# Residual reload by thirds, one more expert split by ScalarE and VectorE, and the gathers regrouped, in a fused transformer layer with mixture of experts

### What is the reference?

```python
h = patch_embedding(x)                    # 16 images, 36 patches + class token, layer norms, positions
h = concatenate([h, txt], axis=1)         # 16 x 69 tokens of 256 numbers, T = 1104
h = h + attention(layernorm(h), wq, wk, wv)         # per image, rotary tables
n = layernorm(h)
shared = gelu(n @ shared_up) @ shared_down          # 256 -> 1024 -> 256
probs = softmax(n @ router_w)                       # 8 experts, the top 2 kept
routed = sum(gate[e] * (gelu(n @ up[e]) @ down[e]) for the token's two experts)
out = h + shared + routed                           # all in float32
```

### What does the change do?

The residual is stored and reloaded by thirds: the first third of `base` is loaded once its two groups are stored, the others likewise. ScalarE stores the residual of groups 2 and 3 earlier in its order. VectorE makes the small tables (`ecmp` to `additions`) before it waits for the product of the dispatch table, instead of behind it. Expert 2 is split no longer by GpSimd but in eight pieces of 128x512, the high part by ScalarE and the low part by VectorE, one piece a step from shared part 11 (ScalarE) and 15 (VectorE) on. The gathers use four semaphores instead of two, so four loads of rows may be open; 13 of them come before expert 3's split and 19 before the first additions (6 and 14 before).

```diff
@@ -222,7 +222,8 @@
         xn_out = [sem(f"xn_out{i}") for i in range(2)]
         base_kept, base_in = sem("base_kept"), [sem(f"base_in{q}") for q in range(NSG)]
         trash_in = sem("trash_in")
-        rows_in = [sem(f"rows_in{i}") for i in range(2)]
+        rows_in = [sem(f"rows_in{i}") for i in range(4)]
+        p_high = sem("p_high")
         slot_free = sem("slot_free")
         empty_row = sem("empty_row")
         w_in = [sem(f"w_in{i}") for i in range(2)]
@@ -310,16 +311,27 @@
                 i0, i1 = SG * q, min(SG * (q + 1), T // P)
                 sp.dma_start(base[:, i0:i1, :], base_d[P * i0:P * i1, :].rearrange("(i p) d -> p i d", p=P)).then_inc(base_in[q], 16)
 
-            for g in range(NG):
-                rows = slice(GT * g, GT * (g + 1))
+            def keep_normed(g):
                 sp.wait_ge(f_normed, g + 1)
-                sp.dma_start(xn_d[rows, :].rearrange("(b s) d -> s b d", s=SEQ), hn2[:, g % 2, :, :]).then_inc(xn_out[g % 2], 16)
+                sp.dma_start(xn_d[GT * g:GT * (g + 1), :].rearrange("(b s) d -> s b d", s=SEQ),
+                             hn2[:, g % 2, :, :]).then_inc(xn_out[g % 2], 16)
+
+            def keep_base(g):
                 sp.wait_ge(f_base, g + 1)
-                sp.dma_start(base_d[rows, :].rearrange("(b s) d -> s b d", s=SEQ),
+                sp.dma_start(base_d[GT * g:GT * (g + 1), :].rearrange("(b s) d -> s b d", s=SEQ),
                              h[:, GB * g:GB * (g + 1), :]).then_inc(base_kept, 16)
-            sp.wait_ge(base_kept, 16 * NG)
-            for q in range(NSG):
-                load_base(q)
+
+            for g in range(2):
+                keep_normed(g)
+                keep_base(g)
+            sp.wait_ge(base_kept, 16 * GROUPS_OF[0])
+            load_base(0)
+            keep_normed(2)
+            keep_normed(3)
+            for g in range(2, NG):
+                keep_base(g)
+                sp.wait_ge(base_kept, 16 * GROUPS_OF[g - 1])
+                load_base(g - 1)
             sp.dma_start(base[0:ROWS[NT - 1], NT - 1, :], base_d[P * (NT - 1):T, :]).then_inc(base_in[NSG - 1], 16)
 
             def store_base(q):
@@ -328,7 +340,7 @@
                 sp.dma_start(out[P * i0:P * i1, :].rearrange("(i p) d -> p i d", p=P), base[:, i0:i1, :]).then_inc(base_out, 16)
 
             def place_rows(t):
-                sp.wait_ge(rows_in[t % 2], 16 * (t // 2 + 1))
+                sp.wait_ge(rows_in[t % 4], 16 * (t // 4 + 1))
                 if t >= 2:
                     sp.wait_ge(x_tr, t - 1)
                 sp.dma_start(xg[:, t % 2, :], xy_all[:, t, :]).then_inc(x_in[t % 2], 16)
@@ -384,8 +396,6 @@
 
                     pool.wait_ge(ffn_done, tiles_before(x - RING) + 1)
                     pool.sem_inc(slot_free, 1)
-                elif x == 2 and part == 0:
-                    pool.wait_ge(base_kept, 16 * NG)
                 elif x in (RING - 1, RING) and part == 0:
 
                     pool.wait_ge(ffn_done, 1)
@@ -477,11 +487,11 @@
 
             def gather_rows(t0, t1):
                 for t in range(t0, t1):
-                    if t >= 2:
-                        pool.wait_ge(rows_in[t % 2], 16 * (t // 2))
+                    if t >= 4:
+                        pool.wait_ge(rows_in[t % 4], 16 * (t // 4))
                     pool.indirect_dma_start(
                         xy_all[:, t, :], None, xn_d,
-                        bass.IndirectOffsetOnAxis(ap=dest[:, t:t + 1].bitcast(U32), axis=0)).then_inc(rows_in[t % 2], 16)
+                        bass.IndirectOffsetOnAxis(ap=dest[:, t:t + 1].bitcast(U32), axis=0)).then_inc(rows_in[t % 4], 16)
 
             def add_rows(t0, t1):
                 for t in range(t0, t1):
@@ -496,31 +506,30 @@
             pool.wait_ge(trash_in, 32)
             for n in range(2):
                 pool.wait_ge(xn_out[n], 16 * (NG // 2))
-            gather_rows(0, 2)
-            prepare_half(2, 0)
-            gather_rows(2, 3)
-            prepare_half(2, 1)
-            gather_rows(3, 6)
+            gather_rows(0, 6)
+            load_weights(6)
+            gather_rows(6, 10)
+            load_weights(7)
+            turn_done(2)
+            gather_rows(10, FREE_ROWS)
             prepare_half(3, 0)
-            gather_rows(6, 8)
             prepare_half(3, 1)
-            gather_rows(8, 10)
+            pool.wait_ge(base_out, 16 * (NSG + 1))
+            gather_rows(FREE_ROWS, FREE_ROWS + 2)
             prepare_half(4, 0)
-            gather_rows(10, 12)
+            gather_rows(FREE_ROWS + 2, FREE_ROWS + 4)
             prepare_half(4, 1)
-            gather_rows(12, FREE_ROWS)
-
-
-
-            pool.wait_ge(base_out, 16 * (NSG + 1))
-            gather_rows(FREE_ROWS, FREE_ROWS + 1)
+            gather_rows(FREE_ROWS + 4, FREE_ROWS + 6)
+
+
+
             pool.wait_ge(r_additions, 1)
             add_rows(0, 4)
-            t = FREE_ROWS + 1
+            t = FREE_ROWS + 6
             for x in range(RING + 1, NX):
                 for part in range(2):
                     prepare_half(x, part)
-                    n = min(t + (4 if x == RING + 1 else 2), TILES)
+                    n = min(t + 2, TILES)
                     gather_rows(t, n)
                     t = n
                 if x < NX - 1:
@@ -665,9 +674,21 @@
                 act.wait_ge(l_turned, q + 1)
                 nc.scalar.activation(lturn[:, SN * q:SN * (q + 1)], ps[0:NE, 7, 0:SN], ACT.Copy).then_inc(l_taken, 1)
 
+            def expert_high(n):
+
+                part, k = n // 4, n % 4
+                if k == 0:
+                    act.wait_ge(w_in[part], 16 * 3)
+                if n == 0:
+                    act.wait_ge(base_kept, 16 * NG)
+                c = slice(UPW * part + 512 * k, UPW * part + 512 * (k + 1))
+                nc.scalar.activation(ring[:, 2, 0, c], stage[:, part, 512 * k:512 * (k + 1)], ACT.Copy).then_inc(p_high, 1)
+
             shared_act(0, 2)
             flat_high(2)
-            shared_act(2, 4)
+            shared_act(2, 3)
+            flat_base(2)
+            shared_act(3, 4)
             flat_norm(3)
             shared_act(4, 5)
             logits_copy(0)
@@ -678,10 +699,12 @@
             act.wait_ge(r_sub, 1)
             nc.scalar.activation(rout[:, 1, :], rout[:, 0, :], ACT.Exp).then_inc(r_exp, 1)
             shared_act(6, 8)
-            flat_base(2)
-            shared_act(8, 10)
             flat_base(3)
-            shared_act(10, NSG * KF)
+            shared_act(8, 11)
+            for n in range(8):
+                shared_act(11 + n, 12 + n)
+                expert_high(n)
+            shared_act(19, NSG * KF)
 
             def x_high(s, c, first=False):
                 act.wait_ge(x_tr, s + 3)
@@ -1318,12 +1341,6 @@
                             lane[:, :].unsqueeze(2).to_broadcast([P, TO, P]), ALU.is_equal).then_inc(r_told, 1)
             shared_parts(13, TABLE_AT)
 
-            dve.wait_ge(r_table_mm, 1)
-            v.tensor_copy(gate[:, :], ps[:, 6, TABLE + TILES:TABLE + 2 * TILES])
-            v.tensor_scalar(dest[:, :], ps[:, 6, TABLE:TABLE + TILES], small[:, S_SPARE:S_SPARE + 1], None,
-                            ALU.add).then_inc(r_table, 1)
-            shared_parts(TABLE_AT, TABLE_AT + 1)
-
             e3 = ecmp[:, :].rearrange("p (t e) -> p t e", e=NE)
             link(v.tensor_tensor(e3, small[:, S_TILE:S_TILE + TILES].unsqueeze(2).to_broadcast([P, TILES, NE]),
                                  rtab[:, 2, :].unsqueeze(1).to_broadcast([P, TILES, NE]), ALU.is_ge))
@@ -1335,13 +1352,6 @@
             link(v.tensor_tensor(ekeep[:, 0, :], ekeep[:, 0, :], ekeep[:, 1, :], ALU.add))
             link(v.tensor_scalar(ekeep[:, 1, :], etab[0:1, :], 5.0, 5.0, ALU.mult, ALU.add))
             v.tensor_tensor(eplace[:, :], ekeep[:, 0, :], ekeep[:, 1, :], ALU.add).then_inc(r_tiles, 1)
-
-            shared_parts(TABLE_AT + 1, 2 * KF + 1)
-            def x_low(s, c, first=False):
-
-                dve.wait_ge(x_hi, s + 3)
-                v.tensor_tensor(xgT[:, c, 1, :, :], ps[:, 4, 0:KD * P].rearrange("p (k t) -> p k t", k=KD),
-                                xgT[:, c, 0, :, :].bitcast(F32), ALU.subtract).then_inc(x_lo, 1)
 
             tile_no = small[0:1, S_TILE:S_TILE + TILES]
             link(v.tensor_tensor(e3[0:1], e3[0:1], rtab[0:1, 2, :].unsqueeze(1).to_broadcast([1, TILES, NE]), ALU.mult))
@@ -1351,9 +1361,36 @@
             link(v.tensor_tensor(ytab[:, 0, :], ytab[:, 0, :], ytab[:, 1, :], ALU.max))
             v.tensor_scalar(additions[:, :], ytab[:, 0, :], 1.0, 16.0, ALU.max, ALU.mult).then_inc(r_additions, 1)
 
-            shared_parts(2 * KF + 1, 2 * KF + 2)
-            shared_end(SG, 2 * SG)
-            shared_parts(2 * KF + 2, 3 * KF)
+            dve.wait_ge(r_table_mm, 1)
+            v.tensor_copy(gate[:, :], ps[:, 6, TABLE + TILES:TABLE + 2 * TILES])
+            v.tensor_scalar(dest[:, :], ps[:, 6, TABLE:TABLE + TILES], small[:, S_SPARE:S_SPARE + 1], None,
```

(27 more changed lines are left out.)

### Where does the old version spend its time?

One profiled execution on the slowest core, in us unless ns is written; L12 is line 12 of the kernel. 1 busy time (PEld: TensorE's weight loads), 2 busy tenths in 40 slices (PEclk: granted clock), 3 DMA queues, 4 the chain that ended last, 5 costly groups with the idle time before them and its releaser, 6 DMA issues.

```text
span 404.4 us, 6701 instructions
## 1 busy us (share of the span) xinstructions
PE 319.3 (79%) x2083; PEld 284.7 (70%) x2084; DVE 166.9 (41%) x396; ACT 150.6 (37%) x326; POOL 213.8 (53%) x156
## 2 busy tenths in 40 slices
PE   1677777997599619948989999906959999999971
PEld 1455476885479619948869898905958999999970
DVE  2266768886525029494323333300321232323220
ACT  2455614667567303212244343402222434342410
POOL 1131308548560000593288884866988887466331
PEclk9989999999598958866999999966987999999997
DMA  7943000314420150135054445143244341354322
GB/s 221 215 136 120 23 30 2 105 56 132 156 72 40 63 167 6 52 117 169 14 187 150 140 145 105 26 169 130 52 156 130 130 130 31 47 78 52 39 28 26
DMA packets 20673, 38.87 MB, mean 96 GB/s; under 512 B 2679, under 2 KB 16974, under 8 KB 18350
## 3 DMA queue, kind: packets, MB, share of 16 engines
q0 software_dynamic: 7392, 25.43, 23.2%
q1 hardware_dynamic: 12974, 12.99, 10.8%
q10 hardware_dynamic: 288, 0.20, 0.2%
HBM read 27.80 MB, written 6.93 MB: 86 GB/s over the span
## 4 chain that ended last, share of the span: by engine, by line
POOL 26%; PE 26%; DMA 17%; DVE 11%; issue 11%; ACT 5%; POOLq 3%; SPq 0%; DVEq 0%; PEldq 0%; ACTq 0%
POOL ring L374 14%; DMA out_tokens<-xy_all,dest 10%; POOL ring L373 6%; PE ps L894 6%; PE ps L843 4%; PE ps L750 4%; PE ps L844 4%; PE ps L845 4%; DMA residual_tokens<-h 3%; POOL xy_all L482 2%; DMA xp<-in_patches 2%; POOLq L489 2%; POOL out_tokens L492 1%; PE ps L726 1%; ACT xT L552 1%
## 5 line engine op out<-in xcount | busy, mean ns | idle before, releaser
L374 POOL TENSOR_TENSOR ring<-stage,ring 128x512 fp32r<-128x512 f32 (+1 forms) x30 | 84.6, 2821 | 2.5
L1367 DVE TENSOR_TENSOR hgT<-ps,hgT 128x512 fp32r<-128x512 f32 x50 | 32.2, 686 | 94.0 <-ACT hgT L716 94.0
L843 PE MATMUL ps<-ring,hgT 128*128 x200 | 58.6, 293 | 2.3 <-issue 2.3
L492 POOL DMA_INDIRECT out_tokens<-xy_all,dest x25 | 39.4, 1574 | 39.3 <-DMA out_tokens<-xy_all,dest 30.3
L482 POOL DMA_INDIRECT xy_all<-normalized_tokens,dest x25 | 24.5, 979 | 64.5 <-DVE dest L1323 47.1
L843 PE MATMUL ps<-ring,xgT 128*128 x100 | 42.7, 427 | 19.7 <-POOLq L379 18.6
L844 PE MATMUL ps<-ring,hgT 128*128 x200 | 56.6, 283 | 0.0
L845 PE MATMUL ps<-ring,hgT 128*128 x200 | 56.5, 283 | 0.0
L708 ACT ACTIVATE hg<-ps 128x512 f32<-128x512 f32 x50 | 29.9, 598 | 69.5 <-PE ps L845 69.5
L373 POOL TENSOR_SCALAR ring<-stage 128x512 fp32r<-128x512 f32 (+1 forms) x30 | 39.2, 1306 | 7.5 <-PEq L973 7.2
L844 PE MATMUL ps<-ring,xgT 128*128 x100 | 40.4, 404 | 0.0
(11 more groups left out here) (175 smaller groups left out, 637.8 us busy)
## 6 DMA issues: line engine op xcount, KB each, us to landing
stage<-in_w_up POOLq DMA_DIRECT2D x9, 1024.0 KB, 5.5
stage<-in_w_dn POOLq DMA_DIRECT2D x9, 1024.0 KB, 5.3
xg<-xy_all SPq DMA_DIRECT2D x25, 128.0 KB, 1.9
xp<-in_patches SPq DMA_DIRECT2D x5, 324.0 KB
normalized_tokens<-hn SPq DMA_DIRECT2D x4, 276.0 KB
residual_tokens<-h SPq DMA_DIRECT2D x4, 276.0 KB
ring<-in_tok_w SPq DMA_DIRECT2D x1, 768.0 KB, 6.9
base<-residual_tokens SPq DMA_DIRECT2D x2, 384.0 KB, 3.5
```

The costliest lines, as they stand in the source:

```text
L374: return nc.gpsimd.tensor_tensor(lo, stage[:, part, c0:c1], hi.bitcast(F32), ALU.subtract)
L492: pool.indirect_dma_start(out, bass.IndirectOffsetOnAxis(ap=dest[:, t:t + 1].bitcast(U32), axis=0), xy_all[:, t, :], None, compute_op=ALU. ...
L843: nc.tensor.matmul(o, a[0], b[0], start=n == 0, stop=False)
L1367: v.tensor_tensor(hgT[:, c, 1, 4 * half:4 * half + 4, :], ps[:, turned_bank + half, :].rearrange("p (k t) -> p k t", k=4), hgT[:, c, 0, 4 ...
```

### What were the times without the change?

| what | value |
|---|---|
| median of three runs | 409.59 us |
| the profiled execution's own time, and its span | 406.26 us, 404.4 us |
| TensorE matmul busy | 319.3 us (79%) |
| GpSimd busy | 213.8 us (53%) |
| VectorE, ScalarE busy | 166.9 us (41%), 150.6 us (37%) |
| chain that ended last, by engine | POOL 26%, PE 26%, DMA 17%, DVE 11%, issue 11% |
| shared expert, its steps | about 104 to 200 us |
| distance of two steps there when nothing stands | 2.11 us (VectorE's `hid` at 192.34 and 194.45) |
| distance of two routed tiles | 6.7 us (VectorE's `xy_all` at 223.06, 229.94, 236.63) |
| last routed tile's result, last addition issued | 395.55 us, 397.02 us |

### What happened to the run time?

Run time went down by 8.8%.

The changed kernel takes 372.62 us (median of 4, 371.07 to 374.95), the kernel before 409.13 us (median of 4) beside it: ratio 0.9117, 95% interval 0.9056 to 0.9177, so about 36 us or 8.8% less. The forecast was 376 us. The profiled execution has a span of 369.1 us (404.4 us before).

The account below looks back on a forecast made before the run. TensorE's dependent shared-expert steps, then GpSimd's splitting of routed weights, were taken to set the end. Gains of 10.5 (residual), 9.5 (tables) and 13.5 us (routed) sum to 33.5, from 409.6 to 376 us; 368 to 388 in 8 of 10 cases.

Parts of the forecast that it names:

- The residual: Shared expert: reloading by thirds cuts TensorE's 12.49 us wait for VectorE to about 1.7 us, gaining 10 to 11 us.
- The small tables: Shared expert: moved into the wait for the table product, they cost about 3 us of idle time, gaining 9 to 10.
- Pieces in the shared steps: Shared expert: expert 2's added pieces, about 0.6 us on ScalarE and 0.7 on VectorE, fit in a 2.1 us step.
- The routed experts: Room for six more gathers, 1.3 us each, and four open loads cut TensorE's 18.6 us weight wait to about 5.
- Four open loads: Routed experts: four open loads of rows remove some 5 us of waits, within the 13 to 14 us routed gain.
- The end: Tail of the kernel: the additions follow the gain, since GpSimd reaches them about as much earlier.
- The way to the other side: Shared steps: inserted copies and subtractions delay hid, say 3 us over 12 steps; tail additions hold, 412 us; slower 0.02.

### Why was the prediction right, and which terms were off?

The forecast was 376 us, with 10.5 us from the residual, 9.5 us from the small tables and 13.5 us in the routed experts; measured are 372.62 us, and 35.3 us less in the span of the profiled execution. The main cause is that TensorE no longer stands: after 100 us it waited 23.6 us for VectorE's `hid` (the low part of a shared step's Gelu result) and 18.6 us for weights from GpSimd, and waits 6.5 and 6.1 us now. Up to the end of the shared expert 23.0 us were gained (200.63 to 177.62), 12.3 us behind it. The reload by thirds alone gave 3.0% of the time and the moved tables alone 2.3%, 21.8 us together; the remaining 14 us of the 36 belong to expert 2's split, the gathers that took its room, and the four open loads.

- **The residual.** Forecast: TensorE's 12.49 us wait falls to about 1.7 us, 10 to 11 us gained. It fell to 1.73 us. With this part alone the kernel took 395.75 us beside 407.80 us, 12 us less. The wait was forecast right; the rest is about what was lost in the step behind it, which took 3.9 us at a granted clock of 0.51 (150.31 to 154.23 us) where a step takes 2.1 us at 1.00. Before, VectorE had one order for everything: the addition of the first third stood in front of a subtraction that TensorE needed, and its rows, which were in the first two groups, were reloaded only when the last group was stored. The chain that ended last has that store and the reload:

```profile
135.12 10.22 DMA residual_tokens<-h
145.35 3.17 DMA base<-residual_tokens
```

  Now the first third is reloaded from 107.14 us on, long before it is needed.

- **The small tables.** Forecast: they are dear because they ran beside GpSimd's split, and moved they cost about 3 us of idle time; 9 to 10 us gained. The mechanism held: moved they take 3.3 us (150.75 to 154.08). The size was too low: the forecast set 25 us against 35 for the stretch from the dispatch table to the end of the shared expert, measured are 23.3 against 35.7, 12.4 us. With the tables put back in their place but no split of GpSimd beside them, the kernel took 369.99 us and the operation on `etab` 0.20 us; in the kernel before it took 4.07 us and ended at 174.49 us, GpSimd's pass of 4.60 us at 174.45. So it was the neighbour, not the place. TensorE stood 3.55 us for `hid` twice there, and both times matmuls of 0.52 us instead of 0.33 followed, the lower of the two clocks (0.50 from 176.0 to 180.5 us). The granted clock of the whole stretch rose from 0.77 to 1.00, which is 5 us of TensorE's busy time. About 1.5 of these 5 us fell in a step ahead of any small table (3.65 us long, 0.56 from 164.5 to 168.2 us); no run isolates what lowered the clock there.
  The Trainium skill, page "SBUF — State Buffer", section "Who interferes with whom", says that a VectorE instruction with two SBUF inputs contends with a GpSimd instruction that reads SBUF, and that copies and `tensor_scalar` in a two-port mode do too, the later one standing until the earlier ends. The traces agree. In the kernel before:

```profile
168.28 1.71 DVE L1328 TENSOR_TENSOR ecmp<-small,rtab 128x200 f32<-128x200 f32 x1
170.02 0.36 DVE L1330 TENSOR_REDUCE etab<-ecmp 128x25 f32<-128x200 f32 x1
```

  `ecmp` with two SBUF inputs took 1.71 us against 0.35 moved, and ended at 169.99, GpSimd's 1.95 us pass at 169.77; `etab`'s `tensor_scalar` took 4.07 against 0.18, while the reduction with one input that started within the same pass took 0.36 us, and the subtractions of `hid`, with one input in PSUM, kept 0.54 to 0.56 us before and after.

- **Pieces in the shared steps.** Forecast: expert 2's split in pieces of 0.6 us on ScalarE and 0.7 us on VectorE fits into a step of 2.11 us. They took 0.62 and 0.68 us, the steps stayed 2.1 us apart (156.24, 158.34), and with expert 2 given back to GpSimd the stretch from the first gather to TensorE's first routed matmul was no shorter (23.06 us both). Right.

- **The routed experts.** Forecast: the split of expert 2 is no gain by itself but makes room for six more gathers, at 1.3 us each, and with 5 us from four open loads TensorE's wait for weights falls to about 5 us, 13 to 14 us gained. The wait is 6.1 us, the stretch up to the last tile 13.8 us shorter. Seven more gathers, not six, stand ahead of expert 3's split (13 instead of 6). With expert 2 given back to GpSimd the kernel took 380.23 us, with the gathers grouped as before 379.31 us, each 7.6 us more by the ratios (0.9304 and 0.9305 against 0.9117): so either half alone leaves much of the gain behind. With expert 2 back, its two halves and the 13 gathers do not fit in before expert 3, which then begins 8.6 us late, and TensorE's longest wait grows by the same 8.6 us (6.1 to 14.7). With the gathers back, four more of them, at 1.3 us each, stand ahead of the second half of expert 5 and six ahead of expert 6, and the waits for weights grow by 6.5 us (6.1 to 12.6).

- **Four open loads.** Forecast: about 5 us of waits. With the gathers grouped as before but four open, the waits for weights were 12.6 us, 6.0 less than in the kernel before, whose gathers waited 2.94 and 2.58 us between the splits of experts 5 and 6 and did not there. In the new grouping, with two open again, expert 3's split begins 4.2 us later after the first gather, the waits for weights are 10.4 us instead of 6.1, and the kernel took 375.54 us, about 3.8 us more, if the overlapping intervals are read by their middles. Near the forecast.

- **The end.** Forecast: the additions to the output follow, and so cost nothing. Nearly: from the last tile's result to the end it is 10.4 us, 8.9 us before. The last additions of GpSimd, the kernel after:

```profile
351.68 1.55 POOL L502 DMA_INDIRECT out_tokens<-xy_all,dest  x1 [3.06 <-DMA out_tokens<-xy_all,dest]
357.17 1.55 POOL L502 DMA_INDIRECT out_tokens<-xy_all,dest  x1 [3.94 <-DMA out_tokens<-xy_all,dest]
361.70 1.55 POOL L502 DMA_INDIRECT out_tokens<-xy_all,dest  x1 [2.98 <-DMA out_tokens<-xy_all,dest]
```

  These last ones follow each other at 4.5 to 5.5 us, each waiting for the one before to land, so the last one goes out 2.5 us after its tile is ready (359.23), where it was 1 us before (396.03 and 397.02) and 1.5 to 2.2 us in the experiments. This is the one place where some gain was lost, 1.5 us.

Counted from a point ahead of all that the change touches (a load of weights that GpSimd issues at 92.72 us before and 94.33 us after), the gain is 12.2 us up to the dispatch table, 12.4 us to the end of the shared expert, 13.8 us in the routed experts, less 1.5 us at the end: 36.9 us where the forecast had 33.5. The two terms that were too small are the residual's, by the slow step behind the wait, and the tables', by 3 us; the tail's loss was left out and took part of that back, so the total is nearer than its terms. The shared expert was forecast to end near 179 us; its own terms, 10.5 and 9.5 us from 200.6, give 180.6, and it ended at 177.6. The way to the other side, that the pieces delay `hid` in every step, did not happen.

### What carries over to other kernels?

Look for a wait on "all of it" where the consumer needs the first part: 12 us of 409 hung on a counter that waited for four groups instead of two. Price a small operation by what runs beside it, not by its size, and put it where the other engine stands; an operation on 25 elements a partition took 4.07 us, TensorE stood 3.55 us for what came behind it, and ran at half the clock after that. Moving work off the engine that will be the bottleneck is worth what is put into the room it leaves: do both in one change, and count how much the engine must have done by the time the bottleneck starts.

### What did the runs show that was not expected?

- In the kernel after, giving expert 2's split back to GpSimd costs 7.6 us, grouping the gathers as before 7.6 us, and two open loads instead of four 3.8 us. That is 19 us, yet the three together can have given only about 14 us (0.9117 against 1 - 0.0299 - 0.0234 = 0.9467 for the other two parts, of 409 us). It would fit that what one of them saves on GpSimd is of use only beside the others; but each ratio is open by some 2.5 us either way, and no run undoes two of them at once.
- The small tables gave 12 us in the shared expert and only 9 to 10 us at the end when moved alone, since GpSimd then came 2.3 us late to expert 3.
- With two open loads a gather waits mostly 0.4 to 0.7 us for the last but one to land, but 2.9 to 4.9 us where that one was issued right behind a 1024 KB load of weights, and 2.58, 2.94 and 5.46 us in the same place in the kernel before. No run takes the load away, so that it is the cause is not shown.
